# Other PSUM banks for one graph weight product and the last outputs, and a new order of work, in a graph and Mamba-2 kernel

**Profile.** One profiled execution on the slowest core, in us unless ns is written; L12 is line 12 of the kernel. 1 busy time (PEld: TensorE's weight loads), 2 busy tenths in 40 slices (PEclk: granted clock), 3 DMA queues, 4 the chain that ended last, 5 costly groups with the idle time before them and its releaser, 6 DMA issues.

```text
span 185.6 us, 3484 instructions; the slowest of 8 cores (182.9 to 185.6 us)
## 1 busy us (share of the span) xinstructions
PE 159.3 (86%) x1016; PEld 100.7 (54%) x1016; DVE 132.8 (72%) x446; ACT 121.2 (65%) x313; POOL 78.0 (42%) x116
## 2 busy tenths in 40 slices
PE   0101887999999999999899999998999999899981
PEld 0000433764565564544544665756768677587871
DVE  0536546765679886525875799899999889959861
ACT  2124435977595692145599976998889894993450
POOL 7902021222062557050043326216887559279621
PEclk9999999999999999999999999999999999999998
DMA  4999999999996500000003000300001400122021
GB/s 93 262 340 303 345 319 337 338 289 303 328 330 231 177 5 0 0 0 0 0 4 85 0 4 0 85 3 0 4 0 35 111 0 4 28 60 60 0 74 45
DMA packets 11331, 21.35 MB, mean 115 GB/s; under 512 B 1200, under 2 KB 4528, under 8 KB 11312
## 3 DMA queue, kind: packets, MB, share of 16 engines
q1 hardware_dynamic: 11312, 21.12, 36.9%
HBM read 18.50 MB, written 1.05 MB: 105 GB/s over the span
## 4 chain that ended last, share of the span: by engine, by line
PE 61%; DVE 13%; DMA 13%; issue 4%; POOL 2%; ACT 2%; SPq 1%; POOLq 0%; DVEq 0%
PE bank L1345 22%; DMA work<-in_adj_t 13%; PE bank L1330 7%; PE bank L1415 6%; PE bank L1474 4%; PE bank L1484 4%; DVE graph L955 3%; PE bank L1514 3%; PE bank L1368 2%; PE bank L1381 2%; PE bank L1460 2%; PE bank L1438 1%; PE bank L1478 1%; PE bank L1440 1%; DVE graph L996 1%
## 5 line engine op out<-in xcount | busy, mean ns | idle before, releaser
L1345 PE MATMUL bank<-graph,xd 128*128 128x512 f32 x128 | 62.9, 612 | 0.7 <-DVE graph L826 0.7
L509 ACT ACTIVATE graph<-graph 128x512 f32<-128x512 f32 (+7 forms) x26 | 19.8, 763 | 22.0 <-DVE graph L801 15.3
L1345 PEld LDWEIGHTS bank<-graph,xd 128*128 128x128 f32 x128 | 22.5, 197 | 20.3 <-issue 17.2
L357 POOL TENSOR_TENSOR rsd<-deg,half 128x1 f32<-128x1 f32 x16 | 10.1, 629 | 45.6 <-DVE deg L817 45.5
L955 DVE SCALAR_TENSOR_TENSOR graph<-graph,w_late 128x512 f32<-128x512 f32 x36 | 27.3, 773 | 0.6 <-ACT graph L569 0.5
L1330 PE MATMUL bank<-ident,graph 128*128 128x128 f32 x120 | 17.7, 279 | 6.5 <-ACT graph L509 6.5
L516 ACT ACTIVATE graph<-bank 128x512 f32<-128x512 f32 (+3 forms) x36 | 18.5, 526 | 6.7 <-PE bank L1330 6.7
L1330 PEld LDWEIGHTS bank<-ident,graph 128*128 128x128 f32 x120 | 14.2, 142 | 16.1 <-ACT graph L509 9.9
L1415 PE MATMUL bank<-xnT,w_late 128*128 128x512 f32 x40 | 21.2, 616 | 0.0
L390 POOL TENSOR_TENSOR graph<-Ex,graph 128x256 f32<-128x256 f32 x16 | 12.3, 773 | 18.2 <-ACT Ex L587 11.3
L798 DVE TENSOR_TENSOR graph<-graph,work 128x768 f32<-128x768 f32 (+6 forms) x15 | 12.1, 807 | 10.6 <-DMA work<-in_adj_t 10.6
(11 more groups left out here) (119 smaller groups left out, 333.3 us busy)
## 6 DMA issues: line engine op xcount, KB each, us to landing
graph<-in_adj SPq DMA_DIRECT2D x5, 448.0 KB, 12.1
work<-in_adj_t SPq DMA_DIRECT2D x5, 384.0 KB, 15.4
graph<-in_adj SPq DMA_DIRECT2D x5, 384.0 KB, 15.2
work<-in_adj_t SPq DMA_DIRECT2D x7, 256.0 KB, 12.5
work<-in_adj_t SPq DMA_DIRECT2D x4, 448.0 KB, 11.2
work<-in_adj_t SPq DMA_DIRECT2D x5, 320.0 KB, 14.6
graph<-in_adj SPq DMA_DIRECT2D x5, 320.0 KB, 15.1
graph<-in_adj SPq DMA_DIRECT2D x6, 256.0 KB, 6.4
```

Of the source, the lines that this page charges most:

```text
L509: a_.activation(cols, cols, ACT.Relu, accum_out=rsp[:, j, slot:slot + 1]).then_inc(relu_done, 1)
L1345: ins = t_.matmul(p_lap[q][:, :], xd[:, k, :], S_[:, k, q * LT:(q + 1) * LT], start=(k == 0), stop=(k == KT - 1))
```

**Starting point.**

- time, median of 3 runs (lowest, highest): 187.35 us (185.96, 202.1)
- profiled execution, its own time: 187.35 us
- its span, slowest core: 185.6 us
- spans of the 8 cores: 182.9 to 185.6 us
- TensorE (PE) busy: 159.3 us, 86%
- VectorE (DVE) busy: 132.8 us, 72%
- ScalarE (ACT) busy: 121.2 us, 65%
- GpSimd (POOL) busy: 78.0 us, 42%
- largest group: the products, 128 matmuls: 62.9 us
- HBM read, written: 18.50 MB, 1.05 MB
- chain that ended last: PE 61%, DVE 13%, DMA 13%, issue 4%

**Reference program.**

```python
# per batch element: x is 2048 x 128, adj is 2048 x 2048, all float32
A = relu((adj + adj.T) * 0.5)
d = sum(A, axis=1) ** -0.5                       # 0 where the sum is not positive
L = eye(2048) - d[:, None] * A * d[None, :]
x = x + relu(L @ (layernorm(x) @ gnn_W))

zxbcdt = layernorm(x) @ W_in                     # 256 z, 384 xBC, 4 dt
xBC = silu(causal conv with 4 taps over the tokens)
dt = softplus(dt + dt_bias)
Y = scan over 16 chunks of 128 tokens, 4 heads, state 64:
    exp(segsum(dA)) * (C B^T) @ (x dt)  +  C @ state * exp(cumsum(dA))
Y = (Y + D * x_conv) * silu(z)
Y = Y * rsqrt(mean(Y * Y) + eps) * norm_w
x = x + (Y @ W_out) @ W_lin + b_lin
```

**Patch.**

- The graph weight product of group 1 is written to the bank of the decays (`p_diff`) and no longer waits for the transposed sums of group 0; `normed(1)` has that wait now, and the first `decay_l` waits until the product has been read.
- The last two outputs go to two other banks (`p_ip`, `p_front`) and don't wait for the results before them; the last sum of squares goes to `p_diff` and waits for the last decay's reading instead of the mean before it.
- In HBM the pieces of the adjacency matrix and of its transpose lie in turn in one tensor instead of in two.
- The lists of all engines but SyncE are put in a new order. The parts at the start and the end of three lists are shown.

```diff
+        def w_bank(f):
+            return p_diff if f == 1 else p_front
+        def out_bank(t):
+            return {NT - 2: p_ip, NT - 1: p_front}.get(t, p_out)
+        def ss_bank(t):
+            return p_diff if t == NT - 1 else p_e
...
-                cols, take = slice(a * P, b * P), slice(PIECE_AT[n], PIECE_AT[n + 1])
+                cols, take = slice(a * P, b * P), slice(*PIECE_AT[n][:2])
...
             def gnn_weights(f):
-                wait(pe, cumT_done, f)
+                if f != 1:
+                    wait(pe, cumT_done, f)
                 if f == 0:
                     pe.wait_ge(w_landed, 16)
+                if f < 2:
                     pe.wait_ge(mir_done, len(ORDER))
...
             def normed(f):
+                if f == 1:
+                    pe.wait_ge(cumT_done, 1)
...
             def decay_l(h, c):
+                if n == 0:
+                    pe.wait_ge(gnn_done, 2)
...
             def squares(t):
-                wait(pe, ss_done, t)
+                if t < NT - 1:
+                    wait(pe, ss_done, t)
+                else:
+                    pe.wait_ge(l_exp, KT)
...
             def output(t):
-                wait(pe, out_done, t)
+                if t < NT - 2:
+                    wait(pe, out_done, t)
...
   VectorE, start
             add(0)
+            stats(0)
+            stats(1)
             add(1)
-            stats(0)
             add(2)
-            stats(1)
             add(3)
-            stats(2)
             degree(0)
...
   VectorE, end
             gate(3, 0)
-            gate(3, 1)
+            operands(3, 3)
+            next_state(3, 2)
             decayed_g(3, 3)
             skip(3, 2)
-            next_state(3, 2)
-            operands(3, 3)
+            gate(3, 1)
+            gate(4, 0)
             result(2)
-            gate(4, 0)
+            skip(3, 3)
             gate(4, 1)
-            mean_square(3)
-            skip(3, 3)
             gate(5, 1)
             gate(5, 0)
+            mean_square(3)
+            mean_square(4)
             result(3)
-            mean_square(4)
+            mean_square(5)
             result(4)
-            mean_square(5)
             result(5)
...
   TensorE, end
             output(2)
+            chunk_out(3, 3)
             squares(3)
-            chunk_out(3, 3)
             output(3)
             squares(4)
+            squares(5)
             output(4)
-            squares(5)
             output(5)
...
   GpSimd, end
-            bias(3)
+            rms_pow(2)
             decayed_x(3, 2)
             scaled_c(3, 2)
+            bias(3)
+            decayed_x(3, 3)
             scaled_c(3, 3)
-            rms_pow(2)
-            decayed_x(3, 3)
```

More of the change, by code:

```diff
@@ L56, with places @@
 PIECE_MAX = max(b - a for _, a, b in PIECES_T) * P
[L59 to L63, removed]
+def places():
+    at, end = [], 0
+    for (_, a, b), (_, at_a, at_b) in zip(PIECES, PIECES_T):
+        mid = end + (b - a) * P * P
+        at.append((end, mid, mid + (at_b - at_a) * P * P))
+        end = at[-1][2]
     return at
-PIECE_AT, PIECE_T_AT = places(PIECES), places(PIECES_T)
+PIECE_AT = places()
 EARLY = {"W_out_t": DI, "W_lin": F, "norm_w": 2}
@@ L127, in over, with gnn_mamba @@
     return a.to_broadcast(shape)
-def gnn_mamba(nc, x, adj, adj_t, early, late, out):
+def gnn_mamba(nc, x, adj, early, late, out):
     with ExitStack() as ctx:
@@ L1010, in mean_square @@
                 wait(dve, rms_done, last_of_group_before(t))
-                v_.tensor_scalar(ssm[:, first:end], p_e[:, 384 + first:384 + end], EPS, None, ALU.add).then_inc(ss_done, 1)
+                v_.tensor_scalar(ssm[:, first:end], ss_bank(t)[:, 384 + first:384 + end], EPS, None, ALU.add).then_inc(ss_done, 1)
             def result(t):
@@ L1106, in _ @@
             add(25)
+            degree(14)
             diagonal(13)
-            degree(14)
             normed_x(13)
+            degree(15)
             diagonal(14)
             normed_x(14)
-            degree(15)
+            normed_x(15)
             diagonal(15)
-            normed_x(15)
             gnn(0)
@@ L1161, in _ @@
             link(1, 8)
-            operands(0, 0)
             link(1, 9)
             link(1, 10)
-            decayed_g(0, 0)
+            operands(0, 0)
+            operands(0, 1)
             cum_part(1, 0)
@@ L1170, in _ @@
             cum_part(1, 3)
+            conv_tap(1, 0, 2)
+            next_state(0, 0)
             conv_tap(1, 2, 2)
-            operands(0, 1)
-            conv_tap(1, 0, 2)
             skip(0, 0)
             gnn(2)
-            next_state(0, 0)
             residual(2)
@@ L1181, in _ @@
             conv_tap(1, 0, 1)
+            conv_tap(1, 0, 0)
+            shift2(2)
             operands(0, 2)
-            shift2(2)
-            conv_tap(1, 0, 0)
+            conv_tap(1, 2, 1)
             skip(0, 1)
             next_state(0, 1)
-            conv_tap(1, 2, 1)
+            operands(0, 3)
             conv_tap(1, 1, 2)
-            operands(0, 3)
+            conv_tap(1, 2, 0)
             conv_tap(1, 1, 1)
-            decayed_g(0, 3)
+            skip(0, 2)
             steps_in(2)
             conv_tap(1, 1, 0)
+            link(2, 0)
+            decayed_g(0, 3)
             next_state(0, 2)
-            skip(0, 2)
-            link(2, 0)
             link(2, 1)
@@ L1211, in _ @@
             cum_part(2, 1)
+            cum_part(2, 2)
             skip(0, 3)
-            cum_part(2, 2)
-            next_state(0, 3)
             cum_part(2, 3)
             operands(1, 0)
+            operands(1, 1)
+            next_state(0, 3)
             decayed_g(1, 0)
-            operands(1, 1)
             decayed_g(1, 1)
@@ L1230, in _ @@
             operands(1, 2)
+            conv_tap(2, 2, 2)
             shift2(3)
-            conv_tap(2, 1, 1)
-            next_state(1, 1)
-            skip(1, 1)
-            operands(1, 3)
-            conv_tap(2, 1, 0)
-            conv_tap(2, 2, 1)
-            conv_tap(2, 0, 0)
+            conv_tap(2, 0, 0)
+            next_state(1, 1)
+            operands(1, 3)
+            skip(1, 1)
+            conv_tap(2, 2, 1)
+            conv_tap(2, 1, 1)
             decayed_g(1, 3)
             conv_tap(2, 2, 0)
+            conv_tap(2, 1, 0)
             next_state(1, 2)
@@ L1254, in _ @@
             link(3, 6)
-            operands(2, 1)
-            link(3, 7)
             decayed_g(2, 0)
             decayed_g(2, 1)
+            link(3, 7)
+            operands(2, 1)
             link(3, 8)
+            conv_tap(3, 0, 2)
+            link(3, 9)
             conv_tap(3, 1, 2)
-            link(3, 9)
-            conv_tap(3, 0, 2)
             link(3, 10)
-            decayed_g(2, 2)
-            operands(2, 2)
             next_state(2, 0)
@@ L1268, in _ @@
             cum_part(3, 0)
+            operands(2, 2)
+            decayed_g(2, 2)
             cum_part(3, 1)
+            cum_part(3, 2)
             mean_square(1)
-            cum_part(3, 2)
+            conv_tap(3, 1, 1)
+            cum_part(3, 3)
             conv_tap(3, 0, 1)
-            cum_part(3, 3)
-            conv_tap(3, 1, 1)
+            skip(2, 1)
             next_state(2, 1)
-            skip(2, 1)
             operands(2, 3)
             conv_tap(3, 0, 0)
+            conv_tap(3, 2, 2)
             decayed_g(2, 3)
-            conv_tap(3, 2, 2)
+            skip(2, 2)
             next_state(2, 2)
-            skip(2, 2)
             conv_tap(3, 2, 1)
@@ L1521, in _ @@
             diagonal_t(1)
+            product(0, 2)
+            diagonal_t(2)
+            product(0, 0)
+            product(0, 3)
+            product(0, 1)
             mirror(1)
-            diagonal_t(2)
-            product(0, 1)
-            product(0, 3)
-            product(0, 2)
+            product(1, 0)
+            diagonal_t(3)
+            product(1, 1)
+            product(1, 2)
             mirror(2)
-            product(0, 0)
-            product(1, 3)
-            diagonal_t(3)
-            product(1, 0)
-            product(1, 1)
+            product(2, 3)
             mirror(3)
             mirror(4)
-            product(2, 1)
+            product(2, 2)
             mirror(5)
-            product(2, 0)
             mirror(6)
@@ L1540, in _ @@
             mirror(7)
+            product(2, 1)
             mirror(8)
             mirror(9)
-            product(1, 2)
+            product(3, 2)
+            product(3, 1)
             mirror(10)
+            product(2, 0)
             mirror(11)
+            diagonal_t(5)
             mirror(12)
-            product(3, 0)
-            product(3, 2)
-            diagonal_t(5)
-            product(3, 3)
-            mirror(13)
-            mirror(14)
-            product(4, 3)
-            mirror(15)
-            product(2, 2)
-            product(4, 1)
-            diagonal_t(6)
-            mirror(16)
-            product(4, 0)
-            product(3, 1)
-            mirror(17)
```

(94 more changed lines are left out.)

222 lines of the change are left out of this document (110 added, 112 removed).

**Predicted.** From about 60 us on the kernel was taken as bound by TensorE's own work, so only its idling and the end could be won. Terms of -0.5, -0.9, -0.3 and +0.5 gave -1.2 us: 186.1 us, range 184.0 to 188.2.

**Outcome.** Change in run time: -0.82%.

| | before | after |
|---|---|---|
| time, median of 16 runs | 186.77 us | 184.92 us |
| ratio after to before, 95% interval | | 0.9918 (0.989 to 0.9946) |
| first product starts, mean of 8 cores | 20.6 us | 18.4 us |
| second piece of the eighth row of blocks is added (start), mean (latest core) | 49.1 (50.0) us | 47.8 (48.6) us |
| first `gnn` starts, mean (latest core) | 75.9 (76.7) us | 74.6 (75.4) us |

What follows compares the result with a forecast made beforehand.

Steps and rivals of the forecast that it cites:

- four terms of the sum: Whole kernel: second group -0.5 us, end's banks -0.9, earlier last chunk product -0.3, start +0.5; together -1.2 us.
- the 0.9 us for the banks of the end: End: with banks of their own, last sum, mean, power and result follow at once, ending near 181.4 instead of 182.36 us.
- the start was charged 0.5 us: Start: second row's statistics wait for x before an addition; first degree about 1.4 us later, TensorE idle anyway, 0.5 us lost.
- the middle was to gain 0.5 us: Second group: its graph product no longer waits for group 0's transposed sums, TensorE's only such wait; 0.5 us gained.
- 0.3 us more at the end: End: moving the last chunk product's operands forward and the power aside gives perhaps 0.3 us more.
- the interleaved layout moves the same bytes: Loads of the adjacency pieces: the layout moves the same bytes, so nothing was counted for it.
- three additions that pile up behind the load of x: Start, VectorE: additions pile up after statistics waiting for x until 12.92 us; first degree about 1.4 us later, 0.5 us charged.
- The strongest way to the other side: Start: late additions hold back ring buffers, loads fall behind; 1.4 us and some 2 us of loads move everything, to 189.5 us.

**Why the prediction was right in its sum and wrong in its terms.**

The prediction was 1.2 us less than before (186.1 us of 187.35), within a range of 184.0 to 188.2 and with 0.83 on a change of less than 2%. The kernel took 184.92 us, 1.5 us less than before by the ratio of 0.9918. The direction, the size and the range held. But of the four terms of the sum only the 0.9 us for the banks of the end came true: the start was charged 0.5 us and gained 1.4, the middle was to gain 0.5 us and lost 0.5, and 0.3 us more at the end did not appear. That these errors nearly cancel is luck.

**Main cause.** The gain comes from the two ends of the kernel. At the start, the pieces of the adjacency land earlier with those of the matrix and of its transpose in turn in one tensor: with that layout alone the kernel took 186.23 us beside 187.25, and the latest core's first group (its `gnn`, the mark that ends the start) began at 75.4 us in place of 76.7. At the end, other banks for the last outputs and sums take the waits out of the last stretch: with the end alone the kernel took 185.96 us beside 187.25, and the stretch from the last decays to the last result fell from 9.8 to 8.9 us on every core. With layout, start and end together but the middle left as it was, it took 184.31 us beside 187.34, a ratio of 0.9868, so the parts of the gain add up.

**The start: the step that failed.** The prediction said that the interleaved layout moves the same bytes and counted nothing, and that three additions that pile up behind the load of x would delay the first degree by 1.4 us and cost 0.5 us. Measured was a first group that starts 1.4 us earlier (74.55 us for 75.92, means of 8 cores). Over nine kernels with either layout and either order, the layout gives 0.7 to 0.8 us of it and the new order of the lists perhaps 0.3 to 0.4, which is within the 0.5 us by which kernels alike in both differ. "The same bytes" was no measure of the time: in the kernel before, VectorE's additions wait 15.9 us for pieces to land on core 0, in ten waits up to 48.8 us, with the DMA engines busy 0.99 to 1.00, and so pieces that land sooner go into the time. How the layout makes them land sooner stays open. Over 10 to 50 us the mean rate is 321 GB/s before and 322 with the layout alone, and with the old layout put back into the kernel after it is 329 GB/s from 12 to 24 us, as high as with the new one. The additions did pile up, and the degree came 0.8 us later on core 0 (15.54 and 14.75 us). But it was not what held the first product: that stood in the list behind a mirror waiting until 18.74 us for the second row of blocks and a diagonal waiting until 19.87 for its load, while its operands were ready at 16.3. In the kernel after they are ready only at 18.2, but with the mirror moved behind, the product starts at once, at 18.34 us and not at 20.14. A delay of a step costs nothing where another wait ends later.

**The middle, from the first group to the last decays: right about one wait, blind to the new ones.** The prediction gave 0.5 us for the second group's graph product, since TensorE's only wait for the transposed sums was that long. The stretch from the first group to the start of the last product did shrink by 0.5 us, from 46.55 to 46.1 us. Then the rest of the middle gave back more: from the last product to the last decays it took 49.2 us in all kernels with the old middle, and 50.2 as a mean with the new one when only the layout was put back. The new lists place the last group's sums ahead of a decay and a chunk's transposes, where TensorE waits 0.3 to 1.1 us for their input, and it waits 0.5 us more for an exponential; a wait of 0.4 us for the parts of a sum is gone. Over the whole middle, the five kernels with the old one took 95.7 to 95.8 us on each of 40 cores, the kernel after with the old layout 95.7 to 97.3. So the middle cost 0.5 us as a mean where a gain of 0.5 was predicted. Two things make the difference. Where the new wait for the sums' input is 0.6 us, the middle is as long as before (95.7 to 95.8 us on nine cores at a granted clock of 1.00); where it is 1.1 us, it takes 96.5 to 96.6 (six cores). And on some cores the granted clock fell in the middle; the one such core with the old layout took 97.3 us. How much of that is the bank and how much the order was not separated: the run meant to do it, with the bank and TensorE's and VectorE's calls around it alone, took 189.85 us since TensorE's new order met ScalarE's old one and waited 3.3 us for it. Nor was the order tried without the bank.

**The end: right about the banks, wrong about the chunk product.** The prediction took 0.9 us from the banks of the last two outputs and the last sum, and 0.3 us from an earlier last chunk product. The stretch shrank by 0.9 us with the new end alone (9.8 to 8.9) and by 1.0 in the whole change. The banks are needed for it: with the old banks in the new order it took 10.2 to 10.8 us, longer than before the change. Whether they would have done it in the old order, as the prediction's sum supposes, no run shows. The 0.3 us did not appear: the last chunk product did start sooner, 2.0 us after the third output instead of 2.8, but the sum of squares that used to run ahead of it, 0.9 us, now runs behind it.

The Trainium skill's page "PSUM — Partial Sum Buffer", section "PSUM bank collisions raise a hardware error", says to guard PSUM by bank and partition quadrant and not by address. The kernel's semaphores keep to it: outputs to separate columns of one bank wait for each other's reader. The traces show that these waits cost time (0.6 us for the last output with the old banks) and are gone with banks of their own; no run tried the same bank without the wait.

The Trainium skill's page "HBM Reference", section "Specifications (TRN2)", states that a pair of cores shares one memory, about 358 GB/s for each. The rates here, 307 to 345 GB/s from 12 to 24 us with all cores loading, lie below that, over nine kernels; whether the shared memory is what the layout relieves, no trace here shows.

**The strongest way to the other side** in the prediction was that late additions keep back the ring buffers, so that loads fall behind, to 189.5 us. The late additions did hold transfers back, the eighth piece of the transpose from 10.06 to 13.55 us on core 0, but the DMA engines stayed fully busy from 12 to 20 us (1.01), and row 7's second piece was added earlier, not later (47.8 us as a mean for 49.1).

**What to carry to other kernels.**

Price a reordering stretch by stretch, between marks with the same work ahead of them and on all cores: a sum near the truth hid a start 1.9 us better and a middle 1 us worse than foreseen, and the layout moved the latest core, which sets the time, 1.1 to 1.8 us where the mean moved 0.7 to 0.8. Near the end, where banks of finished stages lie idle, give the last few small outputs one each, together with an order that lets them run side by side; that order without the banks made the end longer than no change did (10.2 us for 9.8). When part of a set of hand-ordered lists is tried, take the calls of all engines that meet there.

**What the runs showed of the hardware.**

The same bytes in the same order of transfers, read from one interleaved tensor instead of two, landed sooner and more evenly: the latest core added row 7's second piece at 48.3 to 49.0 us in four kernels with that layout and at 50.0 to 51.3 in five without it. Why is not shown.

The new middle has short idle times from 150 to 156 us, where TensorE was busy for 5.89 of 6 us on core 0 of the kernel before, and on some cores the granted clock fell after them, from 1.00 to 0.50 (2.4 to 1.2 GHz). This is core 3 of the kernel after by stretches (start and end, length, busy us of PE, PEld, DVE, ACT and POOL, granted clock, DMA share, GB/s):

```profile
144.00:150.00 6.00, 5.97 (x52) 3.90 (x50) 5.90 (x19) 5.75 (x16) 4.13 (x4) 1.00 0.07 19
150.00:152.00 2.00, 0.86 (x12) 0.51 (x7) 2.00 (x6) 1.33 (x3) 1.89 (x3) 1.00 0.00 0
152.00:154.00 2.00, 2.00 (x25) 1.99 (x24) 1.97 (x9) 1.14 (x4) 0.29 (x2) 0.97 0.03 8
154.00:156.00 2.00, 2.00 (x18) 1.22 (x15) 1.36 (x4) 0.00 (x0) 1.90 (x2) 0.50 0.00 0
156.00:158.00 2.00, 1.52 (x11) 0.71 (x11) 2.00 (x6) 0.92 (x3) 1.03 (x2) 0.50 0.00 0
```

TensorE was busy for 0.86 of 2 us from 150 to 152; the clock was at 0.50 from 154 on, and this core's span was 185.3 us beside 182.0 on core 0. Core 2 had the same wait of 1.1 us and stayed at 1.00, so the wait alone does not decide it. With the end's old banks core 3 showed the same as here: 0.50 from 154 to 158 us after 0.94 busy us from 150 to 152, and a middle of 99.2 us. In the kernel after with the old layout, core 4 fell earlier, after the wait of 0.84 us that ends at 141.3 us: it was at 0.50 from about 143 to 146 us (0.81 as a mean of 144 to 150), did 36 matmuls from 144 to 150 us where core 3 of the same execution did 52, and took 97.3 us for the middle; core 4, same columns:

```profile
138.00:144.00 6.00, 5.16 (x45) 4.00 (x44) 5.54 (x20) 4.96 (x11) 1.55 (x2) 0.90 0.46 110
144.00:150.00 6.00, 6.00 (x36) 3.76 (x36) 4.49 (x15) 4.66 (x11) 3.07 (x3) 0.81 0.01 4
```

None of the 40 cores with the old middle had a middle over 95.8 us or a granted clock under 1.00 in it, though they too have a wait of 0.7 us. The run with the second group's bank alone, which waits 3.3 us between 88 and 95 us, had one such fall, on core 4 at 90 us, and a middle of 99.7 us there beside 98.0 on the others. That the idle times cause the fall fits all this, but no run added or removed one of them by itself.
